# Graph network: ScalarE's order in the message stage, one-hots shared with ScalarE, and the order of an attention step

## The edit

In `pna_edges` ScalarE's order within a step changes: the rectifier and root (`deviate`) come ahead of the second half's scaling, and `keep_u` moves from the end to the place behind that scaling, ahead of the square of the mean. In `degrees` ScalarE makes three of the eight upper one-hots of a half turn, as relu(1 - (column - key)^2), and the copies of gathered rows that ScalarE did become DMAs on SyncE's queue. In `attention_edges` TensorE turns a step's first scores ahead of the maxima of the step before, and VectorE scans them ahead of the subtraction.

```diff
 # pna_edges, ScalarE
                 pipeline(act, None, ([(0, pair, 0)] if by_node else []) +
-                     [(lag, square, 0), (lag + 2, lambda t, link: scale(t, link, 1), 0), (lag + 1, deviate, 0), (lag, square_mean, 0),
-                      (lag + 1, lambda t, link: scale(t, link, 0), 0), (lag + 3, keep_u, 0)], rep, steps, peel=6)
+                     [(lag, square, 0), (lag + 1, deviate, 0), (lag + 2, lambda t, link: scale(t, link, 1), 0), (lag + 3, keep_u, 0),
+                      (lag, square_mean, 0), (lag + 1, lambda t, link: scale(t, link, 0), 0)], rep, steps, peel=6)
 # degrees, VectorE (away = -high of the second kind of keys; HOTA = 3)
-                        for n in range(2):
-                            V.tensor_tensor(hot_high[:, b, n], steps[:, 0:TILES].unsqueeze(1).broadcast_to([P, HOTB, TILES]),
-                                            high[:, n, tiles].unsqueeze(2).broadcast_to([P, HOTB, TILES]), ALU.is_equal).then_inc(hot, 1)
+                        for n, first in ((0, 0), (1, HOTA)):
+                            V.tensor_tensor(hot_high[:, b, n, first:HOTB], steps[:, 0:TILES].unsqueeze(1).broadcast_to([P, HOTB - first, TILES]),
+                                            high[:, n, bass.ds(i * HOTS + b * HOTB + first, HOTB - first)].unsqueeze(2)
+                                            .broadcast_to([P, HOTB - first, TILES]), ALU.is_equal).then_inc(hot, 1)
 # degrees, TensorE
                             pe.wait_ge(hot, i * 4 + (2 * b + n + 1))
+                            if n == 1:
+                                pe.wait_ge(made, i * (2 * HOTA) + (b + 1) * HOTA)
 # degrees, ScalarE
-                def keep_own(t, link):
-                    act.wait_ge(got_in[t.h], t.slot(16 * WB))
-                    nc.scalar.copy(mem["own"][:, bass.ds(t.s * WB, WB), :], got[:, t.h]).then_inc(kept_own, 1)
-                node_pipeline(act, None, [(0, keep_own, 0)])
+                act.wait_ge(ready, 1)
+                nc.scalar.preload_act_table(ACT.Square)
+                with act.Fori(0, TILES // HOTS) as i:
+                    for b in range(2):
+                        act.wait_ge(used, i * (2 * HOTS) + (b + 1) * HOTS)
+                        for j in range(HOTA):
+                            m, tile = (b * HOTA + j) % 2, bass.ds(i * HOTS + b * HOTB + j, 1)
+                            nc.scalar.activation(gap[:, m, :], iota[:], ACT.Square, bias=away[:, tile]).then_inc(gapped, 1)
+                            act.wait_ge(gapped, i * (2 * HOTA) + (b * HOTA + j + 1))
+                            nc.scalar.activation(hot_high[:, b, 1, j, :], gap[:, m, :], ACT.Relu, bias=ones[:, 0:1], scale=-1.0).then_inc(made, 1)
 # degrees, SyncE
+                def keep_own(t, link):
+                    sp.wait_ge(got_in[t.h], t.slot(16 * WB))
+                    passed(sp, sems)
+                    sp.dma_start(mem["own"][:, bass.ds(t.s * WB, WB), :], got[:, t.h]).then_inc(kept_own[t.h], 16)
+                node_pipeline(sp, None, [(0, load_index, 0), (1, keep_own, 0)], peel=2)
 # attention_edges, TensorE and VectorE
-                ring_pipeline(pe, [(0, half(turn_scores, 0)), (3, half(turn_back, 0)), (2, half(turn_rows, 0)),
-                                   (0, half(turn_scores, 1)), (3, half(turn_back, 1)), (2, half(turn_rows, 1)), (0, turn_seg)], WSTEPS)
+                ring_pipeline(pe, [(0, half(turn_scores, 0)), (1, turn_seg), (3, half(turn_back, 0)), (2, half(turn_rows, 0)),
+                                   (0, half(turn_scores, 1)), (3, half(turn_back, 1)), (2, half(turn_rows, 1))], WSTEPS)
-                ring_pipeline(dve, [(0, add_scores), (3, half(sum_up, 0)), (1, subtract), (0, half(scan_top, 0)), (3, half(sum_up, 1)),
+                ring_pipeline(dve, [(0, add_scores), (3, half(sum_up, 0)), (0, half(scan_top, 0)), (1, subtract), (3, half(sum_up, 1)),
                                     (1, weigh_attr), (0, half(scan_top, 1)), (0, scan_seg)], WSTEPS)
```

More of the change, by code:

```diff
@@ L48 @@
 HOTS = 2 * HOTB
+HOTA = 3
 assert STATN % STATB == 0 and TILES % HOTS == 0 and STATN * STATF == G1COLS and WSTEPS * WB == TILES and STEPS % 2 == 0 and DSTEPS * DPAIRS == HALF
@@ L272 @@
             "atn_got_used", "atn_x_used", "atn_turned", "atn_copied", "atn_multiplied", "atn_used",
-            "slo_got_used", "slo_turned", "slo_copied", "deg_kept_own", "atn_edge_copied", "atn_edge_used",
+            "slo_got_used", "slo_turned", "slo_copied", "atn_edge_copied", "atn_edge_used",
             "pne_turned", "pne_scanned", "pne_slots_kept", "pne_agg", "pne_product_used", "pne_scaled", "pne_u_turned",
@@ L282 @@
              "pne_biased": 1, "pne_u_kept": 1, "pno_rows": 4}
-FREE_DMA = {"att_pay_stored": 16, "att_stored": 64, "ate_stored": 16,
+FREE_DMA = {"deg_kept_own": 16, "att_pay_stored": 16, "att_stored": 64, "ate_stored": 16,
             "atn_xh_stored": 32, "atn_rows_stored": 32, "slo_x1_stored": 32, "slo_hT_stored": 16,
@@ L689, in degrees @@
         index, got = sb("index", [P, 2, WB], I32), sb("got", [P, 2, WB, 2])
-        kept_own = sems("deg_kept_own")
+        kept_own = sems.pair("deg_kept_own")
+        gap, away = sb("gap", [P, 2, TILES]), sb("away", [P, TILES])
+        made, gapped = sems("deg_act_hot"), sems("deg_gapped")
         index_in, got_in = sems.pair("deg_index_in"), sems.pair("deg_got")
@@ L720, in load_index @@
                     sp.dma_start(index[:, t.h, :], mem["src_src"][:, bass.ds(t.s * WB, WB)]).then_inc(index_in[t.h], 16)
-                node_pipeline(sp, None, [(0, load_index, 0)], peel=2)
+                def keep_own(t, link):
[3 more added lines that the diff above has]
+                node_pipeline(sp, None, [(0, load_index, 0), (1, keep_own, 0)], peel=2)
+                for h, s in enumerate(kept_own):
+                    sp.wait_ge(s, (WSTEPS + 1 - h) // 2 * 16 + 16)
                 for n, (name, tile) in enumerate((("end_src", end_src), ("node_of", node_of), ("slot_of", slot_of), ("dis_s", dis_s))):
@@ L730, in gather_own @@
                     pool.wait_ge(index_in[t.h], t.slot())
-                    pool.wait_ge(kept_own, t.n())
+                    pool.wait_ge(kept_own[t.h], t.slot())
                     passed(pool, sems)
@@ L755, in _ @@
                 link(V.memset(zero[:], 0.0))
+                link(V.tensor_scalar(away[:], high[:, 1, :], -1.0, None, ALU.mult))
                 V.sem_inc(ready, 1)
```

## The program it belongs to

```python
# attention: softmax over the edges of one source, then a sum per source
alpha = leaky(x_i . att_i + x_j . att_j, 0.2)
e = exp(alpha - segment_max(alpha, src)[src])
out = segment_sum(x_j * (e / segment_sum(e, src)[src]), src)
# four message layers
for i in range(4):
    msg = concat([h[src], h[dst]]) @ WM + bM
    deg = segment_sum(1, dst)
    s, mean, mean_sq = segment sums of msg, msg / deg, msg * msg / deg
    var = relu(mean_sq - mean * mean); std = sqrt(var + 1e-30)
    agg = concat([mean, segment_max(msg), segment_min(msg), std, var, s])
    hu = concat([h, agg, agg * amp(deg), agg * att(deg)]) @ WU + bU   # then scaled by 1/sqrt(n)
    h = relu(batchnorm(leaky(batchnorm(hu) @ Wmix + bmix) + h)) + h
# two more convolutions over the same edges
```

## Baseline

| what | value |
|---|---|
| time, median of 3 runs (lowest to highest) | 9560.26 us (9550.29 to 9564.09) |
| the profiled execution, its span | 9566.1 us, 9563.7 us |
| VectorE busy | 5871.6 us, 61% |
| GpSimd busy | 5421.8 us, 57% |
| TensorE (matmul) busy | 4804.6 us, 50% |
| ScalarE busy | 2719.5 us, 28% |
| matmuls of the aggregates (196 steps) | 1609.2 us |
| first scan of the message steps, idle before it | 262.2 us |
| upper one-hots on VectorE (196) | 340.6 us, 1777 ns each |

### Its profile

How to read it: one execution, slowest core, us unless ns; L and a number is a source line. 1 busy time by engine, 2 the same in 40 slices (tenths; PEclk the granted TensorE clock), 3 DMA queues, 4 the chain that set the end, 5 groups by cost and what they waited for, 6 DMA issues and landing times. The chain is left out here.

```text
span 9563.7 us, 135007 instructions
## 1 busy us (share of the span) xinstructions
PE 4804.6 (50%) x31837; PEld 3620.5 (38%) x31837; DVE 5871.6 (61%) x8523; ACT 2719.5 (28%) x8940; POOL 5421.8 (57%) x5492
## 2 busy tenths in 40 slices
PE   0555614885531188758866886688422344320000
PEld 0442103552320177547745774577222243210000
DVE  6558997886853478658865885688555565321011
ACT  0000002442210166636653665466300000000000
POOL 0776725656767655226613660564077676777777
PEclk9555555655555599979998998899655566555555
DMA  1551003444544444364446445544632343322222
GB/s 42 84 81 23 1 1 74 110 103 110 128 91 80 90 125 125 109 224 130 133 121 213 132 132 168 166 132 117 203 68 62 86 114 92 65 58 39 38 39 38
DMA packets 1000561, 944.81 MB, mean 99 GB/s; under 512 B 534460, under 2 KB 714776, under 8 KB 999886
## 3 DMA queue, kind: packets, MB, share of 16 engines
q1 hardware_dynamic: 422994, 492.57, 17.5%
q0 software_dynamic: 175616, 187.21, 13.6%
q10 hardware_dynamic: 401856, 264.02, 8.8%
HBM read 673.69 MB, written 268.04 MB: 98 GB/s over the span
## 5 line engine op out<-in xcount | busy, mean ns | idle before, releaser
L134 POOL DMA_INDIRECT pne_z<-msg_table,pne_index x1176 | 1175.9, 1000 | 1532.7 <-DMA pne_index<-src_slots 1195.6
L1874 PE MATMUL pne_psH<-pne_w_agg,pne_agg 64*128 64x192 f32 x18816 | 1609.2, 328 | 363.8 <-ACT pne_agg L1925 337.1
L1874 PEld LDWEIGHTS pne_psH<-pne_w_agg,pne_agg 64*128 64x128 f32 x18816 | 1555.9, 190 | 521.7 <-issue 509.9
L1913 ACT ACTIVATE pne_scaled<-pne_psH,slot_scal 128x64 f32<-128x64 f32 x4704 | 1006.3, 348 | 189.9 <-PE pne_psH L1874 189.9
L134 POOL DMA_INDIRECT ate_got<-att_table,ate_index x392 | 396.3, 1011 | 436.6 <-DMA ate_index<-ate_rows 322.0
L134 POOL DMA_INDIRECT hid_raw<-x,hid_index x392 | 391.7, 999 | 426.2 <-DMA hid_index<-src_slots 300.1
L134 POOL DMA_INDIRECT att_got<-pay_rows,att_index x392 | 386.3, 985 | 377.6 <-DMA att_index<-edge_of 251.0
L2705 DVE TENSOR_TENSOR fin_y<-fin_got,fin_dis_s 128x512 f32<-128x512 f32 x49 | 34.0, 693 | 908.1 <-DMA fin_x<-x,fin_slots 908.1
L134 POOL DMA_INDIRECT pne_z<-msg_nodes,pne_index x392 | 389.6, 994 | 287.4 <-DMA pne_index<-src_rows 175.9
L134 POOL DMA_INDIRECT atn_got<-att_scan,atn_index x392 | 413.9, 1056 | 191.6 <-issue 122.7
L134 POOL DMA_INDIRECT cou_got<-table,cou_index x392 | 388.8, 992 | 148.6 <-issue 124.4
(11 more groups left out here) (568 smaller groups left out, 12583.9 us busy)
## 6 DMA issues: line engine op xcount, KB each, us to landing
pne_line<-lines SPq DMA_DIRECT2D x784, 128.0 KB
pne_hT<-hT SPq DMA_DIRECT2D x392, 256.0 KB, 3.9
pne_mask<-mask_dst SPq DMA_DIRECT2D x392, 192.0 KB
mix_hT<-hT SPq DMA_DIRECT2D x112, 448.0 KB, 3.4
pno_hT<-hT SPq DMA_DIRECT2D x84, 448.0 KB, 6.1
hT<-pno_hn ACTq DMA_DIRECT2D x84, 448.0 KB, 6.3
att_scan<-ate_out ACTq DMA_DIRECT2D x98, 280.0 KB, 3.6
att_table<-att_rows ACTq DMA_DIRECT2D x98, 260.0 KB
```

What stands on the lines that cost most here:

```text
L134: return pool.indirect_dma_start(out=out, out_offset=None, in_=table, in_offset=bass.IndirectOffsetOnAxis(ap=index, axis=0))
L1874: last = nc.tensor.matmul(psH[:, s, g, j, 0:W], agg[half, t.h, a, cols], w_agg[half, a, :], start=(a == 0), stop=(a == AGGS - 1))
L1913: last = S.activation(scaled[:, s, n, j, g, :], psH[:, s, g, j, c * D:(c + 1) * D], ACT.Copy, scale=scal[:, q, g, col])
```

## Forecast, written ahead of the run

The prediction took a loop through ScalarE's order to bound the message step at 13.0 us, with VectorE limiting after the change. 9,560 less 215 (message stage) and 95 (degrees) gave 9,250 us, range 9,185 to 9,350.

## Timing with the edit

The kernel now needs 2.3% less time.

| | before | after |
|---|---|---|
| median (lowest to highest), us | 9562.17 (9550.29 to 9576.30), 4 runs | 9344.47 (9331.68 to 9346.17), 4 runs |
| ratio, 95% interval | | 0.9769, 0.9755 to 0.9783 |
| profiled execution, span | 9566.1, 9563.7 | 9331.68, 9329.9 |

What follows compares the result with a forecast made beforehand.

Steps and rivals of the forecast that it cites:

- the message stage: Message layers: root ahead shortens ScalarE's loop to about 9.2 us; 230 us possible, 215 us expected.
- the degrees: One-hot loop: three of four VectorE tiles leave, ScalarE shares; 1.0 us off each of 98 halves, 95 us.
- attention: Attention stage: VectorE's 39.7 us wait for ScalarE's exponentials stands behind a store; no gain expected.
- the sum: Whole kernel: 9,560 us less 215 (message stage) and 95 (degrees) is 9,250 us.
- what limited the message stage before: Message step: a loop through ScalarE's order sets the 13.0 us period; no engine is full.
- VectorE becomes the limit: Message step after the change: VectorE needs about 12.1 us, TensorE about 11.4, ScalarE's loop about 9.2.
- with its unavoidable links: Message step: VectorE's about 12.1 us includes links that cannot be avoided.
- the forecast's 130: Message layers 1 to 3: 0.9 us off each of 147 steps, 130 us.
- layer 0: Message layer 0: steps of about 14.5 us gain about 2 us in 49, 100 us.
- The danger that was named: Message stage: TensorE idles for VectorE's sum, clock drops, steps reach 13.5 us; with slow one-hots 9,640 us; 0.02 slower.

## Looking back

### Why the forecast held, with the message stage oversized

**The main cause.** Two parts carry the 218 us. ScalarE's new order in the message stage alone took 110 us off (ratio 0.9887): a loop through ScalarE had set the length of a step, and the new order shortens it until VectorE's own work sets it. The change in the degrees alone, with ScalarE's share of the one-hots, took 83 us off (0.9913). The traces give 122 us for the message layers, 100 us for the one-hot loop and 9 us for attention, together 231 of the 234 us by which the two traced executions differ. The traced execution of the kernel after was the fastest of four, 13 us under their median, which is most of the gap to 218.

**The range held narrowly.** The measured 9,344 us lie 6 us inside the end of the range. Attention's 9 us weren't in the sum, and without them the time would have lain just outside: that it didn't was luck.

**Right: what limited the message stage before.** The forecast read a loop through ScalarE's order of nearly 13 us (half a product, a scaling, the copy into U, squares, a scaling, the root, and TensorE again) and said that the change takes ScalarE's long pieces out of it. Either move alone was enough: with only the root moved ahead the four layers lasted 3252.6 us, with only the copy into U moved 3257.4, against 3359.9 before and 3237.6 with both.

**Right: VectorE becomes the limit. Wrong: its size.** The forecast put VectorE at 12.1 us a step "with its unavoidable links", the pauses in which VectorE waits for its own last result, and the gain at 230 us, of which it counted 215. Layers 1 to 3 went from 13.1 us (1892.8 us over 144 steps) to 12.8 us (1838.3), and the layers as a whole gained 122 us. The step that failed is the size of these pauses, VectorE's hand-overs. One step of the kernel after has four of them: 0.29 or 0.43 us ahead of the first sum of scaled parts, 0.23 ahead of the mean, 0.50 ahead of the second sum, and 0.40 or 0.81 in turn ahead of the first scan. That is 1.6 to 1.8 us beside 11 us of work, where the forecast had allowed about 1.1.

Two of these had been read as waits for ScalarE that would go. In the kernel before, VectorE's own last aggregate ended at 4512.98 us and ScalarE's scaling at 4513.04, and the profile put the wait to the later one:

```profile
4512.30 0.68 DVE L1998 TENSOR_TENSOR pne_agg<-pne_agg,pne_msq 128x512 f32<-128x512 f32 x1
...
4513.50 0.43 DVE L2008 TENSOR_TENSOR pne_u<-pne_scaled 128x256 f32<-128x256 f32 x1 [0.51 <-ACT pne_scaled L1913]
```

In the kernel after, the wait ahead of this sum is as long (0.50 us), although ScalarE has finished its scaling 1.2 us ahead of it (4320.40 against 4321.57), and of the scan's wait 0.40 to 0.81 us stay. That VectorE and not a loop through TensorE sets the pace was shown from both sides: one VectorE operation of 0.60 us less per step gave 107 us (ratio 0.9657 against 0.9769), and one TensorE product less gave nothing (0.9784).

The forecast's 12.1 us does occur. VectorE's code writes out the first six steps of a layer one by one and runs the next 42 in a loop of two steps a turn. Once a layer of the kernel after is running, a written-out step takes 12.11 us, with hand-overs of 0.23, 0.15, 0.43 and 0.25 us, 1.06 together:

```profile
3242.99 1.28 DVE L1989 TENSOR_TENSOR_SCAN pne_sums<-pne_mask,pne_sums,pne_psZ 128x512 f32<-128x512 bf16 x1 [0.25 <-DVE pne_u L2029]
...
3248.02 0.43 DVE L2028 TENSOR_TENSOR pne_u<-pne_scaled 128x256 f32<-128x256 f32 x1 [0.23 <-DVE pne_squares L1990]
...
3249.06 0.69 DVE L2008 TENSOR_TENSOR pne_mean<-pne_sums,pne_line 128x512 f32<-128x512 f32 x1 [0.15 <-DVE pne_u L2029]
...
3253.96 0.43 DVE L2028 TENSOR_TENSOR pne_u<-pne_scaled 128x256 f32<-128x256 f32 x1 [0.43 <-DVE pne_agg L2018]
...
3255.10 1.28 DVE L1989 TENSOR_TENSOR_SCAN pne_sums<-pne_mask,pne_sums,pne_psZ 128x512 f32<-128x512 bf16 x1 [0.25 <-DVE pne_u L2029]
```

The same layer's steps inside the loop take 12.48 and 12.77 us in turn, with the same VectorE work. A written-out step, then two of the loop: us, then busy us (and instructions) of PE, PEld, DVE, ACT and POOL, the granted clock, the DMA share and GB/s:

```profile
3242.99:3255.10 12.11, 11.52 (x115) 9.77 (x114) 10.97 (x16) 9.34 (x35) 8.01 (x9) 1.00 0.53 141
3469.64:3482.12 12.48, 11.20 (x112) 9.54 (x111) 10.97 (x15) 8.88 (x33) 8.88 (x9) 1.00 0.53 133
3456.87:3469.64 12.77, 11.83 (x115) 9.98 (x114) 10.97 (x16) 9.66 (x37) 7.65 (x8) 1.00 0.50 134
```

So the forecast's hand-overs fit the written-out steps, and the loop adds to them. In layers 1 to 3 the steps of the loop average 12.76, 12.65 and 12.65 us, against 12.1 us of the written-out ones; over 126 steps that makes about 74 us (an estimate from these means), and these layers fell 75 us short of the forecast's 130.

The step of the kernel after whose pauses are given above, the second of its turn, has VectorE busy for 10.97 of its 12.87 us:

```profile
4310.39:4323.26 12.87, 11.91 (x115) 9.96 (x114) 10.97 (x15) 9.15 (x35) 8.22 (x8) 1.00 0.47 135
```

An engine that is 85% busy can so be the one that limits; TensorE, 93% busy here, does not. By the Trainium skill's page "Perfetto Trace Analysis", section "Per-instruction lifecycle: what the profiler-reported window actually captures", a semaphore's wait and its propagation lie outside the time that the profile gives to an instruction. The trace agrees: 1.9 us of this step are in no VectorE instruction, and with one TensorE product less the pauses were as long.

**Wrong: layer 0.** The forecast took 14.5 us a step from two steps of a timeline, and a gain of 2 us a step, 100 us in all. The layer's mean was 13.6 us (652.3 us over 48 steps), most of its steps taking 13.4 and 13.7 us in turn; it went to 12.5 us, which is where the forecast had it end, and the gain was 50.5 us. The two steps had caught a slow one: 14.98 us, with the product at 9.65 us instead of about 8.

**Right: the degrees.** Here 95 us were forecast, from one-hots shared so that VectorE and ScalarE need 3.3 to 3.5 us each, and 100 us came: 4.51 us per half turn of the one-hot loop became 3.49 (341.5 us over 98). ScalarE's pair of operations takes 1.165 us per tile from start to start, three tiles make 3.5 us, and VectorE's 1.23 and 2.25 us make 3.5 us as well; both are busy for 325 us of 335 in the middle of the loop. The work of VectorE behind the loop moved with it: its last result of that stage came at 1362.2 instead of 1464.5 us.

**Missed, small: attention.** Nothing was expected, since the exponentials stand behind a store. By the code's order they still do, but the scans lasted 609.4 us before and 600.2 us after, and the kernels divide by the order in attention alone: 608.9 to 609.9 us in the three with the old order, 599.9 to 600.7 us in the five with the new one. VectorE's waits for the exponentials fell from 39.7 to 34.4 us and those for gathered rows ahead of the scores from 35.6 to 31.4 us, which is that amount; what in the new order shortens them wasn't tried.

**The danger that was named.** The forecast's way to a slower kernel was the second half of a product waiting for VectorE's sum, and TensorE falling to a lower clock there. The wait came, 0.96 and 1.54 us in two steps of a timeline, but it ends within VectorE's step. In the kernel with one TensorE product less a step, TensorE even fell to a granted clock of 0.76 in one stretch, its half product took 5.85 instead of 4.17 us, and the step was no longer.

### What to carry to other kernels

Before a wait is counted as a gain, ask what the engine would wait for next: here its own last result had come 0.06 us ahead of the one that the profile names. Size the new limit as the engine's work plus every hand-over of a step inside the loop that runs most of the steps (12.5 to 12.9 us here, against 12.1 for a step written out), and average over the whole stage, not over two steps. When two moves each shorten the same loop, the first one takes nearly the whole gain (107 and 102 us alone, 122 together), and the way to more is then the new limit: here each operation taken off VectorE, and perhaps a loop with more steps to a turn, which wasn't tried.

### What the runs showed of the hardware that was not expected

TensorE's granted clock rose in the one-hot loop, which now does the same matmuls in less time: 0.54 before and 0.83 after, between 790 and 1125 us. Its median matmul went from 534 to 329 ns, the durations at the lower and the upper of its two levels, 1.2 and 2.4 GHz (in stretches with a granted clock of 0.50 four matmuls took 1.49 us, in one at 1.00 they took 0.84). Before, TensorE worked in bursts of four matmuls between waits for VectorE's one-hots; after, mostly in bursts of eight with about 2 us between them. It gained no time, as TensorE waited for ScalarE anyway (149.7 us).

A step of the same VectorE operations is longer inside a loop than written out: 12.10 us against 12.5 and 12.8 us in turn, in layer 0 of the kernel after. VectorE's pause ahead of the first scan is 0.25 us in the written-out steps once a layer is running, and in the loop 0.40 us in the middle of a turn and 0.70 to 0.84 us where, counted from the layer's first scan, a new turn begins; all four layers show it. ScalarE's code writes out the same six steps, but each of these pauses comes after VectorE's own result. What in the loop costs the time, the branch or waits whose counts are worked out anew in each turn, no run separates.
